# Pipelined adapters, stage changes without a clearing barrier, weights staged sooner, expert rows mixed one tile an item

## The chip, the cores and the metric

The kernel runs on one core of one Trainium2 chip. The metric is the time of one execution in microseconds (us). The median of three executions of the kernel before was 1541.19 us (1540.64 to 1543.92).

Engines are named as the profile names them: PE is TensorE (matmul), PEld its weight loads, DVE is VectorE, ACT is ScalarE, POOL is GpSimd, SP is SyncE, which here only issues transfers.

## The reference, cut to what matters

The input `x` is [4, 512, 256] float32, with a context of the same shape. Four steps are each added to `x`:

```python
x = x + attention_0(layernorm(x), ctx)      # 16 heads of 64, causal, biases
x = x + experts(layernorm(x))               # gate: 2 of 8 experts, gelu, 256 -> 1024 -> 256
x = x + attention_1(layernorm(x), ctx)      # 16 heads of 64, |i - j| <= 128, no biases
x = x + adapters(layernorm(x))

def adapters(x):                            # N = 8 adapters, H = R = 64
    base = x @ W_base + b_base
    h = relu(x @ W_enc[n] + b_enc[n])       # for each n
    recon = h @ W_dec[n] + b_dec[n]
    losses = mean((recon - x) ** 2)         # over the tokens and columns of a batch
    adp = connected_idx[argmin(losses)]     # one adapter a batch
    mid = relu(x @ W_down[adp] + b_down[adp])
    return base + mid @ W_up[adp] + b_up[adp]
```

## The kernel before

The 2,048 tokens are 16 tiles of 128 rows. They stay in SBUF as `x_sb` for the whole run. A batch is 4 tiles. Most products are made of three matmuls: each operand is split into a rounded half (`_hi`, written by ACT) and the rest (`_lo`, written by DVE, or by POOL for late weights and for `ad_h_lo`).

The stages follow one another, each as a block of its own with a program for each engine: attention 0 (`att0`), a normalisation of inputs (`in_e`), `gates`, `experts`, attention 1 (`att1`), a normalisation (`in2`) and `adapters`. A block ends when every engine has arrived at its barrier. Then `cleared_semaphores` (line 53) lets POOL drain and clear the stage's semaphores (line 63), and a second barrier of all engines follows (line 64). That happens eleven times, as the semaphores of some buffers are a scope of their own.

**Attention** (`attention`, line 425, used for both). The work is in 32 items, each one batch b and one pair of heads p from 0 to 7. Within an item, PE makes scores of four tiles (`scores`, line 1127), DVE takes the negated maximum (line 914), ACT the exponential and its sum (line 769), DVE and POOL divide by the sum (`norm_of`, line 665 on POOL), PE turns the probabilities (line 1154), ACT and DVE copy them out of the ring of PSUM banks (lines 781 and 938), PE makes probabilities x values (line 1171), and one item later the output projection (line 1199), which DVE adds to `x_sb` (line 948). The order on every engine is written out by hand. PE's order and the four PSUM banks of the ring come from one list of jobs (`queue`, line 469).

The weights come in eight units of 1,024 columns: K0, Q0, V0, V1, O0, Q1, K1, O1, in this order. They share two halves of a stage buffer, so that unit i is loaded by SP when unit i-2 has been split. The first three are split by ACT and DVE, the others by POOL (`split_unit`, line 648), V1 and O0 in item 0 and one more in each of items 1 to 3. The context rows of the next batch (`c_rows`) come behind the weights on SP's queue. At p = 1, DVE takes statistics of the finished batch (`after_batch`, line 950). POOL makes the inverse root (`root_of`, line 673) for the next batch; at p = 4 to 6 it is normalised and transposed.

In attention 1 `made` is set: the rows that the experts made come back from DRAM by indirect transfers on POOL (`gather`, line 687, two for each tile), eight for batch 0 at the stage's start and four in items 0 and 1 of a batch for the next one. DVE mixes them into `x_sb` (`mix_of`, line 955), two tiles in item 2 and two in item 3, with the aggregate of the statistics behind the last. In its prologue, batch 0 is mixed after the three weight units are split. PE makes K and four V units before the tokens are transposed.

**Experts** (`experts`, line 1393): 23 blocks of 256 rows. POOL scatters the rows with 32 indirect transfers at the start, fetches rows of normalisation scales and biases, and late weights, with 45 more, and waits at the end for the last store of results.

**Adapters** (`adapters`, line 1609). `in2` normalises and transposes all four batches behind a table of ACT. Then, for each batch, PE encodes (line 1907 to 1909, `ad_e`), ACT makes `h` and its half, POOL `h_lo` (line 1698), PE decodes into four banks (line 1954), DVE subtracts the tokens (`ad_diff`, line 1876, 64 in all), and ACT squares with a sum (line 1759). After all 16 differences of a batch, PE sums the losses, DVE chooses in twelve steps (`choose`, line 1793), and makes the chosen adapter's `down` weights as a sum over all eight, each times 0 or 1 (`add_down`, line 1816), POOL the `up` weights likewise (line 1714). One batch later PE makes base, down, up and the biases (line 1992) for it, and DVE adds them to `x_sb` (line 1896); SP stores the batch.

Of the kernel before, what the change touches and what calls it, by code (L numbers as in the profile page):

```python
# [5 lines left out]
F32 = mybir.dt.float32  # L6
# [5 lines left out]
P = 128  # L12
D = 256
KD = D // P
B = 4
# [36 lines left out]
@contextmanager  # L52
def cleared_semaphores(nc):

    made = []

    def make(name):
        made.append(nc.alloc_semaphore(name))
        return made[-1]

    yield make

    nc.clear_and_free_semaphores(made)
    nc.all_engine_barrier()  # L64


class Shared:


    def __init__(self, sb):  # L70
# [6 lines left out]
        self.bn, self.mv = sb("bn", [P, NT, 6], F32), sb("mv", [P, NT, 2], F32)  # L77
        self.spare, self.spare_used = sb("spare", [P, 16], F32), 0
# [80 lines left out]

class Adapters:  # L160


    def __init__(self, sb, sem):
        nc_ = E * DH // P
        self.enc, self.dec = sb("ad_enc", [P, KD, E * DH], F32), sb("ad_dec", [P, nc_, D], F32)
        self.base = sb("ad_base", [P, KD, D], F32)
        self.down, self.up = sb("ad_down", [P, KD, E, DH], F32), sb("ad_up", [DH, E, D], F32)
        self.vec_rows, self.b_down_rows = sb("ad_vec_rows", [2 * E + nc_, P], F32), sb("ad_b_down_rows", [E, DH], F32)

        self.bias_rows = sb("ad_bias_rows", [E + 1, D], F32)  # L170
        self.index = sb("ad_index", [P, E], mybir.dt.int32)
        self.w_loaded, self.row_loaded, self.bias_loaded, self.late_loaded = \
            (sem("ad_" + n) for n in ("w_loaded", "row_loaded", "bias_loaded", "late_loaded"))

    def load(self, sp, a):
        n_dec = 2 * E
        row = lambda t: t.rearrange("(a n) -> a n", a=1)
        for k in range(KD):
            sp.dma_start(self.enc[:, :, :].rearrange("p k (n h) -> p k n h", n=E)[:, k, :, :],
                         a["L1_ffn_W_enc"].rearrange("n (k d) h -> k d n h", k=KD)[k]).then_inc(self.w_loaded, 16)  # L180
        sp.dma_start(self.dec[:, :, :], a["L1_ffn_W_dec"].rearrange("(c m) h d -> (m h) c d", m=2)) \
            .then_inc(self.w_loaded, 16)
        sp.dma_start(self.base[:, :, :], a["L1_ffn_W_base"].rearrange("(k d) e -> d k e", k=KD)).then_inc(self.w_loaded, 16)
# [4 lines left out]
        sp.dma_start(self.b_down_rows[:, :], a["L1_ffn_b_down"]).then_inc(self.row_loaded, 16)  # L188
        sp.dma_start(self.bias_rows[E:E + 1, :], row(a["L1_ffn_b_base"])).then_inc(self.bias_loaded, 16)
# [235 lines left out]
def attention(nc, m, tag, w_dram, wo_dram, biases, blocks_of, mask, rows=None, after_loads=None, made=None):  # L425
# [74 lines left out]
    with ExitStack() as ctx:  # L500
# [81 lines left out]
        def unit_raw(i):  # L582
            if units[i][0] == O:
                return stage[:, i % STAGES, :]
# [1512 lines left out]
```

## Time and profile before

| | us |
|---|---|
| median of three executions (lowest to highest) | 1541.19 (1540.64 to 1543.92) |
| the profiled execution: its own time | 1541.94 |
| the profiled execution: its span, first to last instruction | 1540.2 |
| mean granted TensorE clock in it | 0.924 of full |

The span is what the profile divides up. The own time of the profiled execution is 1.74 us longer. A busy share is the time in which an engine executed something, over the span: PE 85%, DVE 67%, ACT 53%, POOL 30%. The clock is the share of full speed that was granted to TensorE.

### The profile page before, as it was taken

To read this page: it belongs to the slowest core of one execution; us is meant where nothing else is said; L and a number is where in the kernel's file an instruction comes from. 1 tells how busy PE (TensorE), PEld (TensorE's weight loads), DVE (VectorE), ACT (ScalarE), POOL (GpSimd) and SP (SyncE) were. 2 spreads that over 40 slices of the span, in tenths; PEclk is the share of its full clock that TensorE was granted. 3 is DMA by queue.
4 is the path that set the end of the run, shared out by engine and by line. 5 is a ranking of instruction groups with operands and counts; after the bars stand their busy time and mean duration, and the time that the engine had idled before them with its cause. 6 is when DMAs were issued, how large, how long until landed. Compare 5 with 4: busy or idle time off the path is not lost. (4 is left out here: it accounts for less than half of the span.)

```text
span 1540.2 us, 26065 instructions
## 1 busy us (share of the span) xinstructions
PE 1307.3 (85%) x8947; PEld 1068.2 (69%) x8947; DVE 1036.1 (67%) x2769; ACT 821.1 (53%) x1992; POOL 458.4 (30%) x568
## 2 busy tenths in 40 slices
PE   5899999999996039889999937799899899995886
PEld 4677777777776028789999925578678677763554
DVE  4687787787774314445555437877877877787776
ACT  4456666666662115556666524356456556655663
POOL 2633223223231430012222127423223222222352
PEclk9999999999996559999999969799999999998787
DMA  6440000000003134545566232000000000002000
GB/s 140 115 141 1 1 15 1 1 2 1 2 1 117 52 102 152 205 169 212 212 216 216 106 103 64 6 1 15 15 1 15 15 1 1 1 2 62 8 21 28
DMA packets 60666, 97.86 MB, mean 64 GB/s; under 512 B 27037, under 2 KB 50490, under 8 KB 54554
## 3 DMA queue, kind: packets, MB, share of 16 engines
q1 hardware_dynamic: 48634, 53.62, 11.3%
q0 software_dynamic: 8112, 41.91, 7.7%
q8 instruction: 74, 1.21, 0.3%
q10 hardware_dynamic: 3792, 0.67, 0.3%
q14 instruction: 54, 0.44, 0.1%
HBM read 83.86 MB, written 19.45 MB: 67 GB/s over the span
## 5 line engine op out<-in xcount | busy, mean ns | idle before, releaser
L670 POOL TENSOR_TENSOR att_probs<-att_probs,att_rsum 128x384 f32<-128x384 f32 x320 | 217.1, 700 | 584.7 <-DVE att_rsum L919 584.0
L769 ACT ACTIVATE att_probs<-att_s,att_negmax 128x256 f32<-128x256 f32 (+3 forms) x512 | 264.8, 527 | 183.4 <-DVE att_negmax L914 183.3
L1154 PE MATMUL att_ring<-ident,att_probs 128*128 128x128 f32 x1280 | 177.9, 281 | 26.4 <-DVE att_pT L938 10.0
L1594 PE MATMUL ex_y<-g_w,ex_a 128*128 128x256 f32 x736 | 190.6, 382 | 0.0
L1154 PEld LDWEIGHTS att_ring<-ident,att_probs 128*128 128x128 f32 x1280 | 137.8, 142 | 69.6 <-issue 40.3
L1496 ACT ACTIVATE ex_a<-ex_h,g_small 128x256 f32<-128x256 f32 x184 | 87.4, 475 | 179.7 <-PE ex_h L1581 177.8
L1532 DVE TENSOR_TENSOR ex_w_lo<-g_w,ex_w_hi 128x512 fp32r<-128x512 f32 x92 | 101.7, 1108 | 101.7 <-ACT ex_w_hi L1488 98.1
L1171 PE MATMUL att_ring<-att_pT,att_v 128*64 128x256 f32 (+1 forms) x1536 | 154.2, 350 | 0.0
L781 ACT ACTIVATE att_pT<-att_ring 128x512 f32<-128x512 f32 (+1 forms) x192 | 98.2, 555 | 87.5 <-PE att_ring L1154 87.5
L1581 PE MATMUL ex_h<-ex_t_hi,ex_w_hi 128*128 128x256 f32 x368 | 136.8, 372 | 2.3 <-DVE ex_t_lo L1526 2.3
L1594 PEld LDWEIGHTS ex_y<-g_w,ex_a 128*128 128x128 f32 x736 | 128.1, 192 | 10.3
L914 DVE CUSTOM_DVE_ANT_0 att_s<-att_s,causal_mask 128x512 f32<-128x512 f32 (+3 forms) x256 | 118.9, 516 | 12.6 <-PE att_s L1139 11.4
L914 DVE CUSTOM_DVE_ANT_0 att_s<-att_s,banded_mask 128x256 f32<-128x256 f32 (+1 forms) x256 | 118.7, 515 | 12.4 <-PE att_s L1139 12.3
L1171 PEld LDWEIGHTS att_ring<-att_pT,att_v 128*64 128x64 f32 x1536 | 98.8, 138 | 39.9 <-issue 1.3
L1488 ACT ACTIVATE ex_w_hi<-g_w 128x512 fp32r<-128x512 f32 x92 | 108.3, 1180 | 9.6 <-PEq L64 9.6
L938 DVE COPY att_pT<-att_ring 128x384 f32<-128x384 f32 (+2 forms) x192 | 105.2, 574 | 2.9 <-PE att_ring L1154 2.9
L1581 PE MATMUL ex_h<-ex_t_lo,ex_w_hi 128*128 128x256 f32 x368 | 105.1, 286 | 0.0
L1581 PE MATMUL ex_h<-ex_t_hi,ex_w_lo 128*128 128x256 f32 x368 | 104.9, 285 | 0.0
L1199 PE MATMUL att_ring<-att_wo_hi,att_z_hi 128*128 128x256 f32 x256 | 80.8, 316 | 27.5 <-DVE att_pT L938 24.4
L769 ACT ACTIVATION_READ_ACCUMULATOR att_probs<-att_s,att_negmax 128x1 f32 x512 | 103.8, 203 | 0.0
L1139 PE MATMUL att_s<-att_k_hi,att_q_hi 64*128 64x256 f32 (+3 forms) x512 | 96.0, 371 | 6.1 <-ACT att_probs L769 3.0
L948 DVE TENSOR_TENSOR x_sb<-x_sb,att_ring 128x512 f32<-128x512 f32 x128 | 82.1, 679 | 2.6 <-PE att_ring L1199 2.5
(305 smaller groups left out, 3072.9 us busy)
## 6 DMA issues: line engine op xcount, KB each, us to landing
g_w<-in_L_ffn_fc_w SPq DMA_DIRECT2D x16, 1024.0 KB, 5.6
ex_rows<-sent_rows SPq DMA_DIRECT2D x23, 256.0 KB, 5.9
made_rows<-ex_y SPq DMA_DIRECT2D x23, 256.0 KB, 2.4
x_sb<-in_x SPq DMA_DIRECT2D x4, 512.0 KB, 6.0
out<-x_sb SPq DMA_DIRECT2D x4, 512.0 KB, 2.9
sent_rows<-in_x SPq DMA_DIRECT2D x1, 1792.0 KB, 24.5
c_rows<-in_ctx SPq DMA_DIRECT2D x3, 512.0 KB, 6.1
g_small<-small_rows SPq DMA_DIRECT2D x8, 134.0 KB, 5.8
```

The source lines that it names most:

```text
L670: pool.tensor_tensor(prob_tile(j, h), prob_tile(j, h), rsum[:, j, h:h + 1].to_broadcast([P, width[j]]), ALU.mult).then_inc(pool_norm_ready, 1)
L769: act.activation(prob_tile(j, h), s_ps[i % 2][:, h, 0:width[j]], ACT.Exp, bias=negmax[:, j, h:h + 1], accum_out=sums[:, j, h:h + 1], scale ...
L781: act.activation(turned_into(q), turned_from(n, q), ACT.Copy).then_inc(pT_act_ready, 1)
L914: dve.tensor_tensor_reduce(tile, tile, mask[:, mask_at[j]:mask_at[j] + width[j]], -1.0, 3.0e38, ALU.add, ALU.min, accum_out=negmax[:, j, h ...
L938: dve.tensor_copy(turned_into(q), turned_from(n, q)).then_inc(pT_dve_ready, 1)
L1139: last = pe.matmul(s_ps[i % 2][:, h, 0:width[j]], q[at, n % 2, P * j:P * j + P], k[at, n % 2, cols], start=(s == 0), stop=(s == 2))
L1154: last = pe.transpose(bank_of("T", n, q)[:, P * s:P * s + P], prob_tile(j, h)[:, P * t:P * t + P], m.ident[:, :])
L1171: last = pe.matmul(bank_of("Z", n)[DH * h:DH * h + DH, 2 * P * g + c0:2 * P * g + c1], v[:, t, DH * (head + h):DH * (head + h) + DH], pT[: ...
L1488: act.activation(w1_hi[:, j % 2, :, 2 * c:2 * c + 2, :], raw1[:, j % 2, :, 2 * c:2 * c + 2, :], ACT.Copy).then_inc(w1_hi_ready, 1)
L1532: dve.tensor_tensor(w1_lo[:, j % 2, :, 2 * c:2 * c + 2, :], raw1[:, j % 2, :, 2 * c:2 * c + 2, :], as_f32(w1_hi[:, j % 2, :, 2 * c:2 * c + ...
L1581: last = pe.matmul(h_ps[n % 4][:, 0:BLOCK], w[:, j % 2, k, s, :], t[:, j % 2, k, :], start=(k == 0 and i == 0), stop=(k == KD - 1 and i == 2))
L1594: last = pe.matmul(y_ps[j % 2][:, i, :], a_sb[:, n % RING, cols], raw2[:, j % 2, s, :], start=(s == 0 and i == 0), stop=(s == NF - 1), ski ...
```

## The change

The diff has six parts.

1. Stages. `stage_semaphores` only collects semaphores. `clear_past` clears the past stages' semaphores on POOL at the start of the next, and no barrier follows. One barrier is at the very end.
2. `Kept`, a stage buffer that outlives a stage. SP loads attention 1's K0 and Q0 into it while the experts run, and the adapters' `enc` and `dec` into it in attention 1.
3. Weights in attention. V1 and O0 are staged in the two halves of the probabilities' buffer, loaded right behind the first units, and split by POOL in the prologue. The three that follow are split in items 0, 1 and 2. ACT's first exponential waits for the first two splits. The statistics of a finished batch move to p = 6, those of the next batch of attention 0 to p = 0.
4. Attention 1's rows. The gathers of batch 0 are issued at the end of the experts' block, ahead of its exit. Later ones are issued one tile an item, and mixed one tile an item, at p = 0 to 3 (for batch 1: one, one and two in p = 1, 2, 3). In the prologue, the transposes and Q come ahead of the V units.
5. Adapters. `in2` is gone; POOL makes the inverse root, and tokens are normalised and transposed a batch at a time (DVE for batch 0, POOL for the others). PE's work is one list over a ring of five banks: within the differences of batch b, batch b+1 is transposed and encoded, and batch b-1 gets its loss sum, choice, base, down and, at the end, up. Two differences are squared in one activation of 1,024 columns. The choice has six steps. The chosen weights and biases come by five indirect transfers, and POOL adds both biases to `x_sb`.
6. Table loads. The experts' block ends with the table of Exp, and attention 1 ends without one.

```diff
-def cleared_semaphores(nc):
+def stage_semaphores(nc, past):
     yield make
-    nc.clear_and_free_semaphores(made)
-    nc.all_engine_barrier()
+    past.extend(made)
+def clear_past(nc, past):
+    if past:
+        nc.clear_and_free_semaphores(list(past))
+    past.clear()
...
     units = [(K, 0), (Q, 0), (V, 0), (V, 1), (O, 0), (Q, 1), (K, 1), (O, 1)]
+    STATISTICS_AT, AFTER_AT = 0, NP - 2
+    STAGED = [0, 1, 0, 2, 3, 1, 0, 1]
+    holder = {i: max([e for e in range(i) if STAGED[e] == STAGED[i]], default=None) for i in range(len(units))}
+    def mixed_at(b, p):
+        if b == 1:
+            return {1: [0], 2: [1], 3: [2, 3]}.get(p, [])
+        return [p] if p < TPB else []
...
+        def staged(i):
+            return stage[:, STAGED[i], :] if STAGED[i] < 2 else probs[:, STAGED[i] - 2, 0:KD * SIDE]
...
-                load_unit(0)
-                load_unit(1)
-                load_unit(2)
+                if not returning:
+                    load_unit(0)
+                    load_unit(1)
+                for i in (3, 4, 2):
+                    load_unit(i)
...
+                if first:
+                    root_of(0)
+                    split_unit(3)
+                else:
+                    split_unit(3)
+                    root_of(0)
+                split_unit(4)
                 if returning:
-                    gather(0, range(TPB))
-                root_of(0)
+                    gather(1, 0)
+                    gather(1, 1)
                 for n in range(N):
...
-                        if n == 0 and i == pool_norms[0]:
-                            split_unit(3)
-                    if n == 0:
-                        split_unit(4)
...
-                    elif n < len(units) - 4:
-                        split_unit(n + 4)
-                    if returning and b + 1 < B and p in GATHER_AT:
-                        gather(b + 1, range(2 * GATHER_AT.index(p), 2 * GATHER_AT.index(p) + 2))
+                    if n < 3:
+                        split_unit(n + 5)
+                    if returning:
+                        if b + 1 < B and p + 2 < TPB:
+                            gather(b + 1, p + 2)
+                        elif b + 2 < B and p >= NP - 2:
+                            gather(b + 2, p - NP + 2)
...
+                    if n == 0 and i == 0:
+                        act.wait_ge(unit_pool, 2)
...
                 if returning:
                     unit_lo_of(0)
+                    unit_lo_of(1)
+                    for t in range(TPB):
+                        mix_of(0, t)
+                    aggregate(0)
                     k_of(0)
-                    unit_lo_of(1)
-                    unit_lo_of(2)
-                    mix_of(0, range(TPB))
...
-                    if p == 1 and b >= 1:
+                    if p == AFTER_AT and b >= 1:
                         after_batch(b - 1)
...
+                    if j == 2:
+                        load_units(sp)
...
                 pool.wait_ge(y_stored[1], 16 * (NBLOCK // 2))
+                for t in range(TPB):
+                    back.gather(pool, m, 0, t)
...
+                for b in range(B + 1):
+                    if b + 1 < B:
+                        u_of(b + 1)
+                    if b >= 1:
+                        fetch(b - 1)
+                    for ch in range(NC):
+                        if b + 1 < B:
+                            h_lo_of(b + 1, ch)
+                        if b >= 1 and ch == 1:
+                            bias_of(b - 1)
+                def fetch(b):
+                    pool.wait_ge(chosen, b + 1)
+                    ge(pool, sd_ready, b)
+                    for k in range(KD):
+                        pool.indirect_dma_start(sel_down[:, k, :], None, down_dram, at(k)).then_inc(down_fetched, 16)
+                    ge(pool, row_ready, b)
+                    pool.indirect_dma_start(sel_bu[:, :], None, b_up_dram, at(3)).then_inc(bu_fetched, 16)
...
+                    pool.indirect_dma_start(sel_up[:, :], None, up_dram, at(2, HD)).then_inc(up_fetched, 16)
...
+                for b in range(B):
+                    for i in range(PAIRS):
+                        difference(b, i)
+                        if b >= 1 and i == 2:
+                            choose(b - 1)
+                        if b + 1 < B and i in (3, 4):
+                            ut_of(b + 1, i - 3)
+                        if b >= 1 and i == 4:
+                            halves_down(b - 1)
+                        if b >= 1 and i == 5:
+                            halves_up(b - 1)
+                        if b >= 1 and i == 6:
+                            middle(b - 1)
                     if b >= 1:
+                        add_out(b - 1)
...
+                for b in range(B):
+                    more = b + 1 < B
+                    for i in range(PAIRS):
+                        decode(b, i)
+                        if b >= 1 and i == 1:
+                            sum_losses(b - 1)
+                        if more and i in (2, 3):
+                            ut_of(b + 1, i - 2)
+                        if b >= 1 and i in (3, 4):
+                            base_of(b - 1, i - 3)
+                        if more and i >= 4:
+                            encode(b + 1, i - 4)
+                        if b >= 1 and i == 5:
+                            down_of(b - 1)
                     if b >= 1:
+                        up_of(b - 1)
...
```

## Rows read from the trace of the kernel before

**Rows 1.** The page: busy time by engine, and TensorE's granted clock in 40 slices.

```profile
PE 1307.3 (85%) x8947; PEld 1068.2 (69%) x8947; DVE 1036.1 (67%) x2769; ACT 821.1 (53%) x1992; POOL 458.4 (30%) x568
...
PEclk9999999999996559999999969799999999998787
```

**Rows 2.** Windows by stage: length; busy PE, PEld, DVE, ACT, POOL; clock; DMA share; GB/s.

```profile
895.50:1391.90 496.40, 435.45 (x3168) 344.18 (x3168) 380.13 (x1167) 267.12 (x751) 161.78 (x175) 0.94 0.06 18
...
1391.90:1405.70 13.80, 6.45 (x32) 4.57 (x33) 10.49 (x27) 8.54 (x17) 5.28 (x5) 0.75 0.77 173
```

**Rows 3.** Line 63, clears at stage ends: count, then duration in ns min/median/max.

```profile
L63 POOLq EVENT_SEMAPHORE_RANGE_CLEAR  x11: 44/92/329, 472.5 to 1539.9; - x11
```

**Rows 4.** Windows of attention 0: batches 0 and 1, item 2, item 7.

```profile
25.50:145.00 119.50, 108.52 (x768) 84.41 (x766) 86.88 (x256) 67.99 (x189) 58.33 (x68) 0.96 0.31 87
145.00:253.70 108.70, 105.14 (x804) 83.30 (x802) 86.16 (x270) 67.66 (x188) 32.26 (x53) 1.00 0.02 6
55.30:74.10 18.80, 13.51 (x80) 9.32 (x80) 10.36 (x32) 8.09 (x23) 7.53 (x10) 0.82 0.58 131
131.90:145.00 13.10, 12.87 (x102) 10.20 (x100) 9.88 (x31) 8.24 (x23) 5.74 (x10) 1.00 0.00 1
```

**Rows 5.** Waits in item 2 of attention 0: total us, times, longest.

```profile
PE att_ring L1111 <- DMA c_rows<-in_ctx: 4.3, 1, 4.3
```

**Rows 6.** Lines 693, 1421 and 605: gathers and POOL's drains at two exits.

```profile
L693 POOL DMA_INDIRECT att_back<-made_rows,slot x32: 943/949/1464, 896.1 to 1196.2; - x32
...
DMA to landing us min/median/max: 2.7/2.9/4.6
...
L1421 POOLq DRAIN  x1: 6350/6350/6350, 887.9 to 887.9; - x1
...
L605 POOLq DRAIN  x2: 862/2604/4346, 460.9 to 1377.8; - x2
```

**Rows 7.** Window of attention 1's prologue, and line 960, the first mixing operation.

```profile
895.50:925.40 29.90, 15.86 (x54) 11.26 (x56) 13.60 (x33) 9.43 (x13) 9.14 (x9) 0.64 0.39 123
...
L960 DVE SCALAR_TENSOR_TENSOR x_sb<-att_back,weight,x_sb x16: 470/475/479, 908.5 to 1223.4; 128x256 f32<-128x256 f32 x16
```

**Rows 8.** Lines 1814 and 663: two-input operations on DVE and POOL.

```profile
L1814 DVE TENSOR_TENSOR ad_bd_terms<-ad_b_down,ad_pick_row x4: 158/647/1137, 1435.2 to 1523.7; 64x8 f32<-64x8 f32 x4
...
L663 POOL TENSOR_TENSOR att_w_lo<-att_stage,att_w_hi x6: 2342/2380/2415, 36.2 to 969.5; 128x1024 fp32r<-128x1024 f32 x6
```

**Rows 9.** Windows of attention 1: batches 0 and 1, items 3, 7 and 11.

```profile
925.40:1052.70 127.30, 106.54 (x738) 83.48 (x735) 97.95 (x276) 63.48 (x183) 57.69 (x52) 0.91 0.07 22
1052.70:1168.10 115.40, 106.97 (x795) 85.11 (x793) 90.89 (x293) 65.32 (x186) 34.56 (x41) 0.97 0.04 10
974.80:996.80 22.00, 15.75 (x99) 12.28 (x98) 16.76 (x44) 8.16 (x23) 7.42 (x6) 0.81 0.00 1
1040.10:1052.70 12.60, 12.60 (x99) 10.09 (x98) 9.94 (x33) 8.06 (x23) 3.23 (x4) 1.00 0.01 1
1095.10:1112.40 17.30, 14.47 (x98) 11.38 (x98) 13.05 (x44) 8.16 (x23) 3.23 (x4) 0.90 0.01 1
```

**Rows 10.** Windows of the adapters, cut at the batches' first differences and the last.

```profile
1405.70:1416.70 11.00, 9.28 (x36) 6.90 (x38) 5.89 (x13) 4.79 (x8) 4.44 (x5) 0.72 0.01 1
1416.70:1437.30 20.60, 14.79 (x81) 8.94 (x77) 17.81 (x32) 16.95 (x42) 5.66 (x6) 1.00 0.00 1
1468.60:1499.60 31.00, 24.77 (x129) 17.29 (x125) 23.37 (x47) 18.05 (x43) 15.20 (x20) 0.83 0.05 18
1499.60:1514.40 14.80, 9.34 (x48) 5.71 (x45) 14.31 (x26) 10.85 (x30) 11.15 (x16) 0.77 0.01 2
1514.40:1540.20 25.80, 16.83 (x97) 13.90 (x95) 14.37 (x42) 3.50 (x7) 0.00 (x0) 0.76 0.12 41
```

**Rows 11.** Lines 1759 and 1698 in the adapters: squares on ACT, subtraction on POOL.

```profile
L1759 ACT ACTIVATE ad_square<-ad_diff x64: 629/631/634, 1417.5 to 1514.5; 128x512 f32<-128x512 f32 x64
...
L1698 POOL TENSOR_TENSOR ad_h_lo<-ad_h,ad_h_hi x16: 1272/1292/1325, 1412.2 to 1499.4; 128x512 fp32r<-128x512 f32 x16
```

More of the change, by code:

```diff
@@ new lines, with __init__, gather, wait @@
+class Returned:
+    def __init__(self, sb, sem, made):
+        self.rows, self.made = sb("back", [P, 2, TPB, D], F32), made
+        self.gathered = [sem(f"gathered{t}") for t in range(TPB)]
+    def gather(self, pool, m, b, t):
+        tile = TPB * b + t
+        for choice in range(2):
+            pool.indirect_dma_start(self.rows[:, choice, t, :], None, self.made,
+                                    bass.IndirectOffsetOnAxis(ap=m.slot[:, choice, tile:tile + 1], axis=0)) \
+                .then_inc(self.gathered[t], 16)
+    def wait(self, eng, b, t):
+        eng.wait_ge(self.gathered[t], 32 * (b + 1))
@@ L801, in _ @@
                     unit_hi_of(2)
-                    for unit in range(TPB):
-                        v_of(unit)
                     ut_of(0, 0)
@@ L813, in _ @@
                 q_of(0)
+                if returning:
+                    for unit in range(TPB):
+                        v_of(unit)
                 for n in range(N):
@@ L838, in _ @@
                 z_of(N - 1)
-                load_table(act, m, ACT.Sqrt)
+                if first:
+                    load_table(act, m, ACT.Sqrt)
             @block.vector
@@ L1209, in _ @@
                     k_of(0)
-                    for unit in range(TPB):
-                        v_of(unit)
                 ut_of(0, 0)
@@ L1216, in _ @@
                 q_of(0)
+                if returning:
+                    for unit in range(TPB):
+                        v_of(unit)
                 for n in range(N):
@@ L1389, in _, with experts @@
                 last.then_inc(ranked, 1)
-def experts(nc, m, g):
+def experts(nc, m, g, back, load_units):
     RING = 4
@@ L1674, in _ @@
             def _(sp):
+                w.load(sp, a)
                 for b in range(B):
@@ L1763, in _ @@
                     if b >= 1:
                         middle(b - 1)
+                    if more:
+                        h_of(b + 1, 2)
+                    squares(b, 3)
+                    if more:
+                        h_of(b + 1, 3)
+                middle(B - 1)
             @block.vector
@@ new lines, in encode @@
+                def encode(b, ch):
+                    wait_bank_free(pe, "E", b, ch)
+                    if ch == 0:
+                        pe.wait_ge(ut_ready, 2 * b + 2)
+                        if b == 0:
+                            pe.wait_ge(w_ready, 1)
+                    f = slice(P * ch, P * ch + P)
+                    for k in range(KD):
+                        last = three(bank_of("E", b, ch)[:, :], enc_hi[:, k, f], enc_lo[:, k, f],
+                                     uT_hi[:, k, tokens(b)], uT_lo[:, k, tokens(b)], k == 0, k == KD - 1)
+                    last.then_inc(enc_done, 1)
```

811 lines of the change are left out of this document (430 added, 381 removed).

## The prediction

> **What bounds the kernel now.** I read the page's busy shares and slices first, then the windows by stage. The profiled execution took 1541.94 us: its span of 1540.2 and 1.74 around it. PE is busy 85%, and its clock line is at full speed in the attentions and lower where engines wait for one another [rows 1]. The last third, which holds the most edits, is attention 1 at 496.4 us and the two stages after it, 13.8 and 134.5 [rows 2]. So the kernel is bound by PE in a steady attention item and by chains elsewhere: prologues, stage ends, the first batch of each attention, the adapters. A saving counts in full only in a chain.
>
> **Stage ends.** Each stage ends in a barrier, POOL's drain and clear, and a second barrier. The clears take 44 to 329 ns [rows 3]; with the drain ahead and the barrier behind I put each at 0.3 to 0.6 us, an estimate, for eleven times. The new code keeps one clear on POOL at each start, beside other engines' first work. Where POOL's first work is late anyway, that costs nothing; its cover is a load or a table. If it is not covered, half comes back. I take the three stage changes ahead of the experts, with four clears, together at -1.7, attention 1's exit -0.8, the final clears -0.8.
>
> **Attention 0.** An undisturbed item, the last of batch 0, takes 13.1 us. Batch 0 took 119.5, which is 14.7 above 8 x 13.1; batch 1 took 108.7, 3.9 above, and batch 2 as much [rows 4]. In batch 0, item 2 has PE waiting 4.3 us for the next batch's context rows, at clock 0.82 [rows 4, 5]. That load sits on SP's queue behind the last weight unit, which waits for a half of the stage buffer. With units V1 and O0 staged in the probabilities' buffer and split in the prologue, the last unit waits for an earlier split, and the rows are issued some 12 us sooner. POOL also gets rid of two splits between its norms. I credit -10 of 14.7 (4.3 stall, 5 lost to the low clock and the late norms behind splits, 0.7 other), and -1.9 in batches 1 and 2, as statistics now sit in an item of less work. Bounds: 0.5 and 1.1 of this. What is next late is PE itself. Taken: **-13.4** (-6 to -16). ScalarE's first exponentials now wait until POOL has split both units; the splits end before the first maximum, so nothing is queued behind it; if not, ScalarE's work behind it is late by up to one split, 4.3 us, and PE's turns with it.
>
> **Experts to attention 1.** The eight gathers of batch 0 come ahead of the experts' exit. A gather is 949 ns on POOL and 0.3 to the next, so 8 take 10.1 us. They come after the last store has landed, where all other engines are idle. POOL's drain at this exit took 6350 ns behind 77 indirect transfers; at an attention's exit, behind 32, up to 4346 [rows 6]. The difference, 2.0 over 45, makes about 0.04 a transfer; 6350 over 77 makes 0.08. Eight more thus add 0.3 to 0.7, and from below nothing. I take +0.6. Against it, attention 1's second barrier and clear, about 0.9, are gone. SP's loads of K0 and Q0, 0.5 MB each, go out at block 2 ahead of the rows of a later block, which SP fetches two blocks early; that cover is some 30 us, and without it one block is late by a landing, about 6. Start of attention 1: **+9.8** (+5 if the drain hides part of the transfers, +12).
>
> **Prologue of attention 1.** Before, 29.9 us from start to the first maximum [rows 7]. Its K and Q weights are now in SBUF, which saves the loads and a table load, and the rows have come, so the mix starts 3.5 us in (a rounding and two subtractions, over 1 us each, an estimate) instead of 13.0 (the first mixing operation is at 908.5). From that mix to the first maximum, at 925.4, it was 16.9, with the V units covered under the mix and the root; now they stand behind Q, ahead of scores: 24 matmuls, at the 15.86 us for 54 of this prologue [rows 7] 7.0, of which I take 6.5 as the clock can only rise. That makes 26.9. VectorE's eight mixing operations at 0.475 [rows 7] and the subtractions run while POOL splits V1, and each reads two SBUF tensors. The rows show what that can cost: a tiny VectorE operation with two SBUF inputs lasted 158 ns alone and 1137 beside POOL's work [rows 8]. A split is two operations, the second of 2.4 us [rows 8], some 4.3 together. The price is between nothing and these 4.3; I take 2. The prologue: 28.9, **-1.0** (-3 to +2). The Trainium skill speaks against this change here: GPSIMD Engine Reference, section Specifications, has VectorE and GpSimd share their SBUF interfaces, with contention where VectorE's instruction has two SBUF inputs. By its rule the whole of the split would be added, a prologue of 31.2; without it, 26.9.
>
> **Items of attention 1.** Steady 12.6. Batch 0 took 127.3, or 26 above; batch 1 115.4, 14.2 above, of which one item with two mixed tiles and the aggregate took 17.3 at clock 0.90; the worst item of batch 0 took 22.0 at clock 0.81 [rows 9]. In batch 0 POOL had five splits and eight gathers between its norms. Now three splits and one or two gathers an item remain, and the mixing is 1, 1 and 2 tiles in items 1 to 3. A mixed tile costs VectorE about 1.34 (two operations of 0.475, its statistics and the waits between), wherever it stands, and before an item end that VectorE holds is lost 1 to 1. So moving saves only where the same work now fits beside PE. Batch 0 -13 (-8 to -20), batch 1 -2.5, batch 2 -1.2, batch 3 -1 (statistics at an item of less work): **-17.7**. What is behind: the norms wait for VectorE's sums, and PE's turns for the norms. Each gather on POOL (1.26) stands ahead of the next item's norm, but POOL is busy only 3.2 of 12.6 us, so it fits.
>
> **Adapters.** Before, from the last normalisation stage's start to the first difference 13.8 + 11.0 = 24.8 us; batch 0 to 1: 20.6, then 31.3 and 31.0 (the second is shown); last batch's differences 14.8; tail to the end 25.8, of which 21.1 to the last addition [rows 2, 10]. In the 31 us, PE is busy 25 at clock 0.83, DVE 23.4, ACT 18, POOL 15 [rows 10]; some 15 us of it run with no difference at all, as the choice, the encoding and the base follow in a chain. New:
> - Start: the weights are there, the stage barrier is gone, only batch 0 is normalised first: I estimate 18.9 to the first difference, -5.9.
> - A period cannot be under its busiest engine. PE: 25, less some 2 for the bias matmuls, is 23 at that clock, less if the clock rises. ACT: 8 squares of 1024 columns (631 ns for 512, so some 1.3 with the read: 10), eight activations for h at 0.69 (5.5), four copies of transposed tokens and the middle's two of the same size (4), rounding: about 21. POOL: four h subtractions at 1.29 (5.2), five gathers (6.3), four normalisations and five bias additions of half that subtraction's size, 0.8 to 1.3 each (9): 20.5 [rows 6, 11]. All of them 20 to 23, in one in-order ring. I take 24.5 for the two middle periods (-13.3 together), 17 for the first (-3.6), and 18 for the last batch's (+3.2), as it now carries the previous batch's output as well.
> - Gathers in place of sums over eight adapters: VectorE reaches the halves two pairs after the choice, some 6 us on, when the first two have cost 2 x 1.26 and 2.9 to land; the fifth lands at 9.2, so VectorE may wait 1 us, and PE's down step and everything behind it as long.
> - Tail: choice of six steps, 1.3; gather and landing 5.4; down, middle, up, addition and the store: 16.6 to the last addition instead of 21.1, -4.5.
> Together **-24.1** (-12 to -33).
>
> **Sum.** -1.7 - 13.4 + 9.8 - 1.0 - 17.7 - 0.8 - 24.1 - 0.8 = -49.7 against the profiled 1541.94, so 1492.2. The median of the runs is 1541.19, 0.75 lower; so I say 1491.5.
>
> **Rivals.**
> - The adapters' pipeline does not hold (0.20): POOL, with gathers behind normalisation and bias additions, is late with h, and VectorE waits for gathers in order, so that periods stay near 30. For: POOL is at 20 in this queue, and a gather takes 2.9 us to land. Against: 5.5 us under the period before. Two periods at 30 give +11: 1502.
> - More overlap than I credit (0.17): periods 21.5 (-6), batch 0 of attention 1 within 6 us of steady (-7), attention 0's whole excess gone (-3), barrier drain shorter (-3): 1472. For: all engines are under 23 in the adapters.
> - VectorE is held by POOL (0.08): the two-input operations of [rows 8] meet splits in both prologues and gathers in items. 11 items x 2 mixing operations x 0.3 (a third of the longest delay there) = 6.6, the full split in the prologue 2.3: +9, 1500.5. Against: before, the mixing operations kept 470 to 479 ns, beside gathers too [rows 7]. This is the rule of the Trainium skill named above (GPSIMD Engine Reference, Specifications).
> - Opposite side (0.03): in attention 1 one mixed tile in each of many items keeps VectorE late at every item's end, PE pauses, and its clock falls to the 1.2 GHz level for part of each of 21 loaded items. Between clock 1.00 and 0.90 an item grew from 12.6 to 17.3 with two tiles in it. To eat 50 us, 21 items must each lose 2.4 more than I put; at 12.1 us of PE work an item that is a clock 0.20 lower than forecast, about 0.75. At 0.65 they lose 3.6 each, 76: 1568. Against: before, with two tiles and the aggregate in an item the clock fell to 0.90 and no lower [rows 9].
> - It changes nothing (0.02): the adapters' gain is eaten by the +9.8 and no item gets shorter: 1540.
>
> **How the numbers follow.** The forecast itself has 0.50 and its own range 1480 to 1501. With the two large rivals, 1472 and 1502, and the unknown costs' bounds, the range is 1468 to 1514. Within 0.2% (3 us, about what a measurement of this kernel can tell from no change) 0.02, slower 0.03, faster 0.95.
>
> **What would show it.** Stage windows: attention 0 shorter by 13, first gather near 888 and attention 1 starting 8 us later than before relative to the last store; no wait of PE for context rows; batch windows of 114 in both first batches; periods of differences of 24 to 25 at a clock above 0.9; squares 64 before, 32 after; tail under 21. The prediction is wrong if the periods stay near 30, if the drain behind the gathers grows by several us, or if items of attention 1 show clocks under 0.9.

## The result and the profile after

The changed kernel took 1531.73 us (median of nine executions, 1529.53 to 1537.15) against 1541.09 for the kernel before in the same sessions: a ratio of 0.9938 (0.9924 to 0.9951). It is faster, but by 0.6% only: 9.4 us where 49.7 were forecast, and outside the range of 1468 to 1514. The profiled execution took 1530.32 us, with a span of 1528.6. Against the 1541.94 of before that is -11.6, and this is the sum that the steps below are held against.

The page after, the same two lines as [rows 1]:

```profile
PE 1292.5 (85%) x8910; PEld 1059.4 (69%) x8910; DVE 1010.9 (66%) x2687; ACT 808.0 (53%) x1922; POOL 476.2 (31%) x578
...
PEclk9999999999996559999999958899999999998897
```

The shares are the same. Where the time went shows only in windows. This first fence is of the kernel before, attention 0 from its start to the first maximum; the second is of the changed kernel: the same stretch, batches 0 and 1 of attention 0 (as in [rows 4]), attention 1's prologue (as in [rows 7]), and its batches 0 and 1 (as in [rows 9]). The columns are those of [rows 2].

```profile
0.00:25.50 25.50, 10.15 (x38) 7.71 (x40) 11.74 (x27) 7.97 (x11) 3.74 (x16) 1.00 0.94 194
```

```profile
0.00:32.40 32.40, 10.56 (x36) 7.45 (x38) 19.13 (x27) 7.97 (x11) 13.08 (x20) 0.93 0.96 199
32.40:141.90 109.50, 105.08 (x768) 82.76 (x768) 81.89 (x256) 68.18 (x189) 49.89 (x64) 0.99 0.28 81
141.90:248.70 106.80, 104.62 (x804) 83.42 (x802) 85.88 (x270) 67.56 (x188) 32.15 (x53) 1.00 0.02 6
899.90:934.10 34.20, 15.30 (x54) 11.22 (x56) 21.09 (x33) 7.81 (x11) 13.94 (x9) 0.57 0.29 92
934.10:1055.30 121.20, 104.77 (x738) 82.42 (x735) 95.25 (x276) 63.62 (x184) 48.49 (x47) 0.93 0.08 21
1055.30:1168.00 112.70, 104.17 (x796) 82.83 (x794) 91.10 (x293) 65.03 (x186) 34.84 (x42) 1.00 0.04 11
```

Read VectorE's column in the first rows. It did 27 operations before and 27 after, in 11.74 us before and 19.13 after. The same operations have become 7.4 us longer, and the first maximum came 6.9 us later. In attention 1's prologue the 33 operations of VectorE took 13.60 us before [rows 7] and 21.09 after. The added time is inside the operations, and not in waits on semaphores.

The timeline of VectorE in attention 1's prologue of the changed kernel (start, duration, line, operation; `x2` means that the duration is that of two together), and POOL's of the same stretch:

```profile
903.34 0.48 DVE L1029 SCALAR_TENSOR_TENSOR x_sb<-back,weight,x_sb 128x256 f32<-128x256 f32 x1
903.85 2.12 DVE L1032 SCALAR_TENSOR_TENSOR x_sb<-back,weight,x_sb 128x256 f32<-128x256 f32 x1
906.00 0.43 DVE L1035 BATCH_NORM_STATS2 bn<-x_sb 128x6 f32<-128x256 f32 x1
906.35 2.10 DVE L1029 SCALAR_TENSOR_TENSOR x_sb<-back,weight,x_sb 128x256 f32<-128x256 f32 x1
908.49 0.48 DVE L1032 SCALAR_TENSOR_TENSOR x_sb<-back,weight,x_sb 128x256 f32<-128x256 f32 x1
...
913.94 1.86 DVE L935 TENSOR_TENSOR att_t<-att_r 128x4 f32<-128x4 f32 x1 [0.56 <-POOL att_r L740]
915.84 0.16 DVE L936 TENSOR_TENSOR att_t<-att_t,att_veps 128x4 f32<-128x4 f32 x1
916.03 2.20 DVE L937 TENSOR_SCALAR att_t<-att_t 128x4 f32<-128x4 f32 x1
```

```profile
903.79 1.89 POOL L725 TENSOR_TENSOR att_w_hi<-att_probs,consts 128x1024 fp32r<-128x1024 f32 x1 [11.10 <-DMA att_probs<-in_L_xattn_Wv]
905.77 2.40 POOL L727 TENSOR_TENSOR att_w_lo<-att_probs,att_w_hi 128x1024 fp32r<-128x1024 f32 x1
912.87 1.04 POOL L740 TENSOR_TENSOR att_r<-att_veps,consts 128x4 f32<-128x4 f32 x1 [4.70 <-DVE att_veps L929]
913.90 1.88 POOL L725 TENSOR_TENSOR att_wo_hi<-att_probs,consts 128x1024 fp32r<-128x1024 f32 x1
915.86 2.35 POOL L727 TENSOR_TENSOR att_wo_lo<-att_probs,att_wo_hi 128x1024 fp32r<-128x1024 f32 x1
```

Each of POOL's four split operations has one operation of VectorE beside it that ends with it: a mixing operation of 0.48 lasts 2.12, the next 2.10, an operation on four columns 1.86 instead of 0.16, another 2.20. Together 1.64 + 1.63 + 1.70 + 2.03 = 7.0 us, on the chain that leads to the first maximum. The statistics (L1035), also VectorE on SBUF, keep their 0.43 beside the same POOL operation. The page SBUF — State Buffer of the Trainium skill, section SBUF: two separate sides, calls the pair of ports that the two engines share an exclusive lock, held for a whole instruction; these rows agree, with VectorE's operation ending within 0.3 us of POOL's.

Attention 0 shows the same, in these three rows of VectorE beside POOL's four operations from 16.01 to 25.51:

```profile
16.00 4.46 DVE L945 TENSOR_SCALAR att_u<-x_sb,mv,att_rstd 128x256 f32<-128x256 f32 x2 [1.21 <-PE att_ring L1184]
...
20.39 2.91 DVE L921 SCALAR_TENSOR_TENSOR att_w_lo<-att_stage,att_w_hi 128x1024 fp32r<-128x1024 f32 x1
...
23.23 2.32 DVE L1071 TENSOR_SCALAR att_bias_q<-att_bias 128x8 f32<-128x8 f32 x1
```

Where POOL does not split beside them, in e1, they take 0.73, 1.22 and 0.17: together 7.6 us less.

The adapters after: start to first difference, batches 0 to 3 cut at their first differences, and the tail, against [rows 2, 10]; and the waits of the second period.

```profile
1392.60:1412.20 19.60, 11.17 (x45) 8.47 (x45) 10.42 (x24) 9.44 (x15) 10.12 (x14) 0.74 0.07 21
1412.20:1434.70 22.50, 18.01 (x78) 11.37 (x80) 12.31 (x20) 14.20 (x25) 7.49 (x7) 0.77 0.00 1
1434.70:1462.40 27.70, 22.86 (x130) 15.77 (x126) 16.85 (x32) 18.92 (x34) 18.73 (x19) 0.94 0.05 11
1462.40:1488.90 26.50, 22.35 (x125) 16.04 (x124) 16.80 (x33) 17.21 (x30) 18.64 (x19) 0.94 0.11 31
1488.90:1506.40 17.50, 13.39 (x78) 9.15 (x78) 14.05 (x29) 8.71 (x15) 9.75 (x12) 0.89 0.16 46
1506.40:1528.60 22.20, 10.85 (x49) 9.21 (x48) 6.57 (x15) 2.89 (x6) 8.83 (x10) 0.65 0.19 59
```

```profile
PE ad_ring L2089 <- POOL ad_u L1807: 3.2, 2, 3.0
...
DVE x_sb L2032 <- POOL x_sb L1841: 1.9, 1, 1.9
```

PE's transposes of the next batch wait for POOL's normalised tokens. POOL has them behind the previous batch's bias additions and two subtractions for `h`.

### The profile page after: what moved, and what is told of

It is laid out like the page before. It is cut to its first block and busy times, and to the rows that moved or that the text cites. A ratio compares the mean times of both kernels' runs of the same rounds, so it can differ in the third digit from the quotient of the medians.

```text
span 1528.6 us, 25646 instructions
## 1 busy us (share of the span) xinstructions
PE 1292.5 (85%) x8910; PEld 1059.4 (69%) x8910; DVE 1010.9 (66%) x2687; ACT 808.0 (53%) x1922; POOL 476.2 (31%) x578
## 5 line engine op out<-in xcount | busy, mean ns | idle before, releaser
L983 DVE CUSTOM_DVE_ANT_0 att_s<-att_s,banded_mask 128x256 f32<-128x256 f32 (+1 forms) x256 | 118.7, 515 | 16.5 <-PE att_s L1212 16.4
L983 DVE CUSTOM_DVE_ANT_0 att_s<-att_s,causal_mask 128x512 f32<-128x512 f32 (+3 forms) x256 | 118.9, 516 | 13.6 <-PE att_s L1212 12.4
L1272 PE MATMUL att_ring<-att_wo_hi,att_z_hi 128*128 128x256 f32 x256 | 81.3, 318 | 27.2 <-DVE att_pT L1007 24.1
```

The source lines that it names most:

```text
L983: dve.tensor_tensor_reduce(tile, tile, mask[:, mask_at[j]:mask_at[j] + width[j]], -1.0, 3.0e38, ALU.add, ALU.min, accum_out=negmax[:, j, h ...
```

## The experiments

All are edits of the changed kernel. "Before" in each ratio is the kernel before, in the same session.

**e1: the prologue's two splits by ScalarE and VectorE.** V1 and O0 are rounded by ScalarE (some 1.06 us each) and subtracted by VectorE (1.22) behind its first q, where it waits for scores; load order and staging stay.

```diff
-    EARLY = 3
+    EARLY = 5
...
-                if first:
-                    root_of(0)
-                    split_unit(3)
-                else:
-                    split_unit(3)
-                    root_of(0)
-                split_unit(4)
+                root_of(0)
...
                 q_of(0)
+                unit_lo_of(3)
+                unit_lo_of(4)
```

> The changed kernel, but V1 and O0 are split in the prologues by ScalarE and VectorE (VectorE behind its first q, where it waits for scores) and not by POOL. Theory (POOL's splits hold VectorE's operations that read SBUF): the first maximum of attention 0 comes back from 32.4 to some 26, attention 1's prologue from 34.2 to some 27.5, item 0 of attention 0 from 16.7 to 13.5; the whole is 13 to 17 us under the changed kernel (about 1516). Rival (the prologues are late because the loads of V1 and O0 stand ahead of the next unit): only item 0's wait for the splits goes, 3 us, and the first maxima stay.

Measured: 1520.77 us, a ratio of 0.9848 (0.9832 to 0.9865). Against the changed kernel's 0.9938 that is 14 us, and 10.1 in the spans of the profiled executions. Attention 0's start to first maximum, and attention 1's prologue:

```profile
0.00:26.20 26.20, 10.03 (x43) 7.64 (x44) 13.79 (x29) 9.76 (x13) 3.75 (x16) 1.00 1.13 229
...
891.90:919.20 27.30, 15.47 (x54) 11.35 (x56) 16.29 (x35) 9.71 (x13) 4.94 (x5) 0.65 0.35 116
```

26.2 instead of 32.4, and 27.3 instead of 34.2. VectorE does two operations more and is busy 5.3 and 4.8 us less. The theory holds for both prologues. Item 0 of attention 0 took 15.3 us where 13.5 was expected. In the profiled executions the total fell short of the 13 to 17 expected: batch 0 of attention 1 took 124.0 instead of 121.2, with the same code in it. With the same three splits on POOL it took 123.0 to 124.0 in e1, e4, e5, e7 and e8, and 121.2 in the changed kernel alone, so differences under 3 us are not read from it.

**e3: POOL waits.** The load order of the changed kernel, but POOL's splits begin when VectorE has its first q.

```diff
-                if first:
-                    root_of(0)
-                    split_unit(3)
-                else:
-                    split_unit(3)
-                    root_of(0)
+                root_of(0)
+                pool.wait_ge(unit_dve, 3)
+                pool.wait_ge(q_ready, 1)
+                split_unit(3)
                 split_unit(4)
```

> The changed kernel with its load order, but POOL begins the two prologue splits only when VectorE has its first q ready. Theory (POOL holds VectorE): first maximum of attention 0 at 25 to 26 and attention 1's prologue at 27 to 28, then the first exponential waits some 7 to 9 us for the splits, so that the total is within 3 us of the changed kernel. Rival (load order): the first maxima stay at 32 and 34 us, and the total is 12 us or more longer.

Measured, in one execution: 1529.82 us.

```profile
0.00:26.10 26.10, 9.94 (x36) 7.71 (x38) 11.67 (x28) 7.87 (x11) 5.39 (x17) 0.96 1.13 229
897.20:923.90 26.70, 14.96 (x54) 10.96 (x56) 13.95 (x32) 7.80 (x11) 6.37 (x4) 0.60 0.29 99
```

Both first maxima come back while V1 and O0 are still loaded first. So neither the load order nor PE's new order was the cause, but that the two engines worked side by side. The gain is given back to the first exponential, which waits for the splits: item 0 of attention 0 took 22.2 us instead of 16.7, that of attention 1 14.8 instead of 12.4. As expected, the total stayed within 3 us of the changed kernel's.

**e2: the old staging and splits**, with all the rest of the change.

```diff
-    STAGED = [0, 1, 0, 2, 3, 1, 0, 1]
+    STAGED = [0, 1, 0, 1, 0, 1, 0, 1]
...
                         norm_of(n, i)
-                    if n < 3:
-                        split_unit(n + 5)
+                        if n == 0 and i == pool_norms[0]:
+                            split_unit(3)
+                    if n < 4:
+                        split_unit(n + 4)
```

> The changed kernel with the weight units loaded, staged and split by POOL as before, in items 0 to 4, and without the wait of the first exponential. Both theories: first maxima of 25.5 and a prologue of 27 in attention 1 (-7 and -7), item 0 of attention 0 -3, and the items of both first batches as slow as before (+13 and +6): within 4 us of the changed kernel. If the early staging is a net gain, this run is slower than it by over 4; if it is a net loss, faster.

Measured: 1535.73 us, a ratio of 0.9951 (0.9934 to 0.9968). Batch 0 of attention 0, the prologue of attention 1 and its batch 0:

```profile
25.50:144.90 119.40, 108.92 (x768) 84.97 (x766) 86.38 (x256) 68.14 (x189) 58.01 (x68) 0.96 0.30 87
...
900.80:928.00 27.20, 15.45 (x54) 11.34 (x55) 14.00 (x32) 7.77 (x11) 4.93 (x5) 0.65 0.24 78
928.00:1058.20 130.20, 108.47 (x738) 85.12 (x737) 99.86 (x276) 63.34 (x184) 56.86 (x51) 0.90 0.09 27
```

The early staging is worth -9.9 in batch 0 of attention 0 (109.5 against 119.4) and -9.0 in that of attention 1 (121.2 against 130.2), and costs +6.9 and +7.0 in the prologues: of 18.9 us, 5.0 are left in the profiled executions. By the ratios, 0.9951 against 0.9938, it is 2, with overlapping intervals, so that the totals alone do not tell the early staging from no gain. The windows do.

**e6: no split on POOL at all.** e1, with Q1, K1 and O1 also split by ScalarE and VectorE, in items 0, 1 and 2.

```diff
-    EARLY = 5
+    EARLY = 8
...
+                    if n < 3:
+                        unit_lo_of(n + 5)
                     max_of(n, 2)
```

> The kernel of e1, with the last three weight units (Q1, K1, O1) split by ScalarE and VectorE too, in items 0, 1 and 2, none by POOL. Theory (POOL's splits hold VectorE's norms, 3.9 us in each of items 1 and 2 of attention 1, against 1.2 for a split by VectorE itself): items 1 and 2 of attention 1 fall from 17.6 and 19.9 to 15 to 17, the whole 4 to 7 us shorter than e1. Rival (VectorE is the bound of these items and its own split costs the same): within 2 us of e1.

Measured: 1515.81 us, a ratio of 0.9834 (0.9796 to 0.9872), which overlaps e1's: the median is 5.0 under e1's, 2 by the ratios, so that the reading is from the windows. Batch 0 of attention 0 and of attention 1:

```profile
26.30:141.20 114.90, 106.81 (x761) 84.41 (x761) 85.11 (x259) 70.72 (x192) 35.78 (x57) 0.96 0.28 81
...
923.50:1039.20 115.70, 103.89 (x739) 81.85 (x736) 89.83 (x280) 65.80 (x186) 35.68 (x40) 0.94 0.08 22
```

In attention 1, batch 0 falls from 124.0 to 115.7, and VectorE is busy 5.4 us less though it does four operations more. The rows of VectorE's norms in item 1 say why: first before the change, then in the changed kernel, then in e6 (count, busy us, mean ns).

```profile
L926 DVE TENSOR_SCALAR att_probs<-att_probs,att_rsum 128x256 f32<-128x256 f32 x4 | 4.5, 1166 | 0.1
```

```profile
L995 DVE TENSOR_SCALAR att_probs<-att_probs,att_rsum 128x256 f32<-128x256 f32 x4 | 5.2, 1334 | 0.1
```

```profile
L993 DVE TENSOR_SCALAR att_probs<-att_probs,att_rsum 128x256 f32<-128x256 f32 x5 | 1.7, 382 | 0.1
```

1334 is a mean of two kinds. In the changed kernel's item 1, two of the four norms took 0.81 us together, and the other two 4.36, beside a split:

```profile
957.97 4.36 DVE L995 TENSOR_SCALAR att_probs<-att_probs,att_rsum 128x256 f32<-128x256 f32 x2
```

```profile
957.80 1.89 POOL L725 TENSOR_TENSOR att_w_hi<-kept_stage,consts 128x1024 fp32r<-128x1024 f32 x1
959.77 2.41 POOL L727 TENSOR_TENSOR att_w_lo<-kept_stage,att_w_hi 128x1024 fp32r<-128x1024 f32 x1
```

Alone, two norms take 0.70, so a split costs VectorE 3.7 us there. POOL's own norms in this item began 0.85 and 0.96 us after POOL was free, when VectorE had their sums, so a late POOL was not what held the item. In attention 0 e6's edit made batch 0 longer, 114.9 against e1's 108.0: items 0 to 2 took 17.6, 14.0 and 16.5 instead of 15.3, 12.5 and 13.5. There a split by ScalarE and VectorE costs more than it frees; which of the two engines makes it so was not tried.

**e5: the gathers at attention 1's start.** e1, with the first eight gathers there and not ahead of the experts' exit.

```diff
                 pool.wait_ge(y_stored[1], 16 * (NBLOCK // 2))
-                for t in range(TPB):
-                    back.gather(pool, m, 0, t)
...
+                for t in range(TPB):
+                    back.gather(pool, m, 0, t)
                 root_of(0)
```

> The kernel of e1 (splits by ScalarE and VectorE), but attention 1's first eight gathers are issued at that stage's start, as before the change, and not ahead of the experts' exit. Theory: the exit's drain falls from 7.0 to 6.4 us and attention 1 starts 10.6 us sooner after the last store; in the prologue the last rows land 13 us in, so that it grows from 27.3 to 32 or 33: 4 to 6 us shorter than e1. Rival (the drain covers the gathers' own landing, so that moving them does not shorten the exit by more than the prologue grows): within 2 us of e1.

Measured: 1515.96 us, a ratio of 0.9839 (0.9801 to 0.9877). The median is 4.8 under e1's, 1.4 by the ratios, whose intervals overlap; the span of the profiled execution, the fastest of four from 1513.5 to 1521.5, is 6.7 under. So the size is read from the trace. POOL's drain at the experts' exit, in the changed kernel and in e5, and e5's prologue:

```profile
L1497 POOLq DRAIN  x1: 16933/16933/16933, 882.8 to 882.8; - x1
```

```profile
L1500 POOLq DRAIN  x1: 6350/6350/6350, 873.7 to 873.7; - x1
...
880.10:914.10 34.00, 14.72 (x52) 10.76 (x54) 16.36 (x34) 9.64 (x13) 13.62 (x13) 0.58 0.38 124
```

POOL's sequencer reaches the drain at once and is held 16.93 us, of which the gathers' execution is 10 and the drain behind them 7.0. The exit is 10.6 shorter in e5, the prologue 6.7 longer. The first maximum comes some 4 us sooner: the exit is as expected, and the prologue is 1 us over the 32 to 33 expected.

**e7: statistics as before** (`STATISTICS_AT, AFTER_AT = 1, 1`), **and e8: mixing in pairs** (`return {2: [0, 1], 3: [2, 3]}.get(p, [])`).

> The changed kernel, with the statistics of a finished batch back at p = 1, and of the next batch of attention 0 at p = 1. Theory (moving them to p = 6 and p = 0 gave the -1.9 of batches 1 and 2 of attention 0, and cost the end of the last batch): batches 1 and 2 of attention 0 take 108.7 again instead of 106.8, and from the last batch's first maximum to the stage's end it is 3.0 us less in attention 0 and 1.7 less in attention 1. Rival: the ends stay, and come from something else.

> The changed kernel, with two tiles mixed in item 2 and two in item 3 of a batch, as before the change (gathers still one tile an item). Theory (one tile an item lets VectorE's added work fit beside PE): items 3 and 4 of batch 1 grow back from 14.6 and 14.1 to some 17 and 15.5, item 1 falls from 14.0, batches 1 and 2 take 1 to 3 us more. Rival (added work at an item's end costs one to one wherever it stands): batches of the same length within 0.5 us.

Measured, in one execution each: 1538.37 and 1539.11 us. Batch 1 of attention 0 in e7, and batch 1 of attention 1 in e8:

```profile
142.70:251.40 108.70, 105.11 (x804) 83.30 (x802) 86.15 (x270) 67.62 (x188) 32.24 (x53) 1.00 0.02 6
```

```profile
1058.10:1173.60 115.50, 106.52 (x794) 85.17 (x793) 91.15 (x293) 65.26 (x186) 34.78 (x42) 0.97 0.04 11
```

Each gives back what the edit had won: 106.8 to 108.7 in e7. In e8 batch 1 took 115.5 against 112.7 in the changed kernel, but 114.2 to 114.4 in five runs with the same code there; batch 2 took 115.7 against 112.4 to 112.7 in all of these, and this is what shows it. One tile an item works, in the batches that have no splits. The ends of both stages came back whole in e7: from the last batch's first maximum to its statistics 109.4 us in attention 0 (112.1 in the changed kernel) and 108.8 in attention 1 (111.5), 2.7 each where 3.0 and 1.7 were expected. Up to the last item's maximum 1.2 of this is seen in attention 0, and next to nothing in attention 1. What comes behind varied between two lengths, 1.6 to 2.6 us apart, in kernels with the same code there (short in e2's attention 0, and in attention 1 of e6, e8 and e9), so that this part stays open.

**e4: VectorE normalises in the adapters.** The line taken out is POOL's, the one put in VectorE's.

```diff
-                    if b + 1 < B:
-                        u_of(b + 1)
...
+                    if b + 2 < B:
+                        u_of(b + 2)
                     if b >= 1:
                         add_out(b - 1)
```

> The changed kernel, but in the adapters VectorE normalises the next batch (four operations of some 0.4 us, ahead of its wait for POOL's biases) and not POOL (4.8 us). Theory (POOL's queue, with u behind the bias additions and the last h, makes PE wait 3.2 and 2.0 us for u and everything behind): periods of differences of 27.7 and 26.5 fall to 24 to 25, the whole 5 to 8 us shorter than the changed kernel. Rival (the in-order ring of PE is the bound, POOL only seems late): within 2 us.

Measured: 1530.08 us, a ratio of 0.9919 (0.9896 to 0.9941), which overlaps the changed kernel's. In the trace the second and third period:

```profile
1437.00:1462.60 25.60, 21.66 (x130) 14.95 (x126) 19.94 (x36) 18.61 (x34) 15.34 (x15) 1.00 0.05 12
1462.60:1486.70 24.10, 21.89 (x122) 15.29 (x122) 16.65 (x32) 17.09 (x30) 12.47 (x14) 0.93 0.12 34
```

27.7 and 26.5 have become 25.6 and 24.1, -4.5 together, but the first period grew from 22.5 to 24.2 with the clock at 0.65. In all, 2.5 us between the first and the last difference: POOL's queue was the cause in the middle periods, and the expected 5 to 8 in the total did not come. In e9, with the same edit, the first period was 22.1 and the sum of all four 89.2, which is 5.0 under the changed kernel's 94.2.

**e9: the corrections together, and e10.** e9 has e1's splits in attention 0, e6's in attention 1, e5's gathers and e4's normalisation. e10 also moves the bias additions to VectorE.

```diff
-    EARLY = 3
+    EARLY = 8 if returning else 5
```

> The corrections together, each where its run spoke for it: in attention 0 V1 and O0 are split by ScalarE and VectorE and the last three units by POOL (e1, as e6 made attention 0's items longer); in attention 1 all units by ScalarE and VectorE (e6, items of batch 0 at 116); the first gathers at attention 1's start (e5); VectorE normalises in the adapters (e4). If the gains add up (-8.3 and -1.6 of e6 in attention 1, -5 of e5, -2.5 of e4 on e1's 1520.8): 1503 to 1506. Rival (they share their waits, above all e5 and e6 in attention 1's prologue, where VectorE waits for rows while it splits): 1508 to 1512.

> The kernel of e9, with the adapters' bias additions (five operations of 128x256 a batch) on VectorE behind its middle step and not on POOL. Theory (POOL's last h subtractions stand behind the biases, and VectorE's last addition waits 1.9 us for them, once a batch): periods fall by 1 to 2 us, and the tail by 1: 4 to 6 us shorter than e9. Rival (VectorE takes 2 us more a batch for them and is as much on the path as POOL): within 2 us of e9.

Measured: e9 1500.99 us (1499.52 to 1506.42), a ratio of 0.9748 (0.9724 to 0.9771); e10 1503.75, 0.9759 (0.9736 to 0.9782). The gains of e9 add up and a little more than the 1503 to 1506 expected: its median is 41 us under that of the kernel before and 31 under that of the changed one (39 and 29 by the ratios). Its prologue of attention 1, batch 0, and two periods of the adapters:

```profile
881.00:914.70 33.70, 14.92 (x54) 10.92 (x55) 16.36 (x34) 9.50 (x13) 13.55 (x13) 0.58 0.38 125
914.70:1030.50 115.80, 103.97 (x738) 81.94 (x737) 89.80 (x279) 65.94 (x187) 35.70 (x40) 0.94 0.08 22
...
1408.20:1433.70 25.50, 21.61 (x130) 14.90 (x126) 19.84 (x36) 18.59 (x34) 15.32 (x15) 1.00 0.05 11
1433.70:1457.80 24.10, 21.92 (x122) 15.17 (x122) 16.64 (x32) 17.10 (x30) 12.47 (x14) 0.93 0.12 34
```

e10 is 2.8 us over e9 by the medians and 1.7 by the ratios, with overlapping intervals, where 4 to 6 less were expected; from the first to the last difference it took 94.0 us against e9's 89.2. The biases are not worth moving: its rival held, that VectorE is as much on the path as POOL.

## Why the prediction was wrong

Step by step, in the profiled executions (forecast, then measured):

| step | forecast | measured |
|---|---|---|
| stage changes ahead of the experts | -1.7 | -1.1 |
| attention 0, start to first maximum | 0 | +6.9 |
| attention 0, batch 0 | -10 | -10.0 |
| attention 0, batches 1 and 2 | -3.8 | -3.7 |
| attention 0, last batch and end | 0 | +2.9 |
| experts' exit to attention 1's start | +9.8 | +9.4 |
| attention 1's prologue | -1.0 | +4.3 |
| attention 1, batch 0 | -13 | -6.1 |
| attention 1, batches 1 and 2 | -3.7 | -3.7 |
| attention 1, last batch and end | -1 | +2.6 |
| attention 1's exit | -0.8 | -0.7 |
| adapters, with the final clears | -24.9 | -12.4 |
| sum | -50.1 | -11.6 |

The prediction's own sum was -49.7, as it took -13.4 for attention 0 where its two terms make -13.8. Of the 38.5 us between the two columns, 12.2 are in the prologues, 6.9 in batch 0 of attention 1, 12.5 in the adapters and 6.5 in the last batches' ends.

- **The step that failed is the price of POOL's splits beside VectorE.** The prediction had the mechanism, with its row [rows 8], and priced it in attention 1's prologue at 2 us between bounds of 0 and 4.3. It was 7.0: both splits lay on the chain, not one, and each of their operations held one of VectorE's (e1, e3). The rest of the term was right: without splits beside it the prologue took 26.7 to 27.3 (e3, e2, e1), and the prediction had 26.9. In attention 0 it was not priced at all: the text asked only whether the splits end before the first maximum, and not what they do to VectorE on its way there. That is +6.9 on a sum that had 0.
- **The same lock was on the path of batch 0 of attention 1.** The prediction put that batch's loss on splits and gathers between POOL's norms, and credited -13. The three splits that stayed on POOL went on holding VectorE's norms, 2.1 us in item 0 and 3.7 in items 1 and 2. e6, which takes them away, brings -11.6 in all (127.3 to 115.7), near what was credited. As a rival it had 0.08 and a price of 9 us, but for mixing operations, which outside the prologue kept 468 to 485 ns, and not for norms. The -6.1 has some luck in it too: 121.2 was taken once, and 123.0 to 124.0 in e1, e4, e5, e7 and e8, with the same splits. The prediction weighed the rule of the Trainium skill on this (GPSIMD Engine Reference, Specifications) at a prologue of 31.2, against 28.9 taken; the trace agrees with the rule and goes beyond that sum, with 34.2, as the second split was left out of it too.
- **The adapters: half of the gain.** The busiest-engine bound was right (PE 22.9 and 22.4 busy in the periods) and the pipeline held, but two terms were mis-sized. The middle periods were 27.7 and 26.5, not 24.5: POOL's sum of 20.5 was near (18.7), but its order was not looked at, with the next batch's tokens behind biases and `h`, and PE waiting 3.2 us for them; e4 gives 25.6 and 24.1. The first period was put at 17 against PE's own 18.0 of work in it, and was 22.5; what holds it above 18.0, no run shows. The window of before that it was compared with had been cut 0.9 us early (21.5, not 20.6, and the next 30.4). The start (-5.2 of -5.9) and the last batch (+2.6 of +3.2) were near; the tail, with the clears, gave -3.6 of -5.3.
- **Right:** the stall for context rows and all of batch 0 in attention 0 (item 2 fell from 18.8 to 13.5, item 3 from 18.2 to 14.5); the later statistics (e7) in batches 1 and 2; one tile an item (e8) where no split is about; the gathers with 10.1 us and 0.6 for the drain (16.93 against 6.35), which e5's trace shows to be a loss of some 4 us where they were put.
- The last batches' ends, +2.9 and +2.6, were put at 0 and -1. In one execution with the old statistics (e7) both were gone, but kernels with the new ones also showed short ends. So only the 1.2 ahead of attention 0's last maximum is put down to the statistics; the rest is open.

## What to carry to other kernels

Before work is moved onto an idle engine, ask what it does to the engine beside it, operation by operation, and look at the durations of the neighbour's operations and not only at waits: a busy sum that grows with the same count is the sign. The four GpSimd operations of two weight splits cost VectorE a delay each, of up to their own length, in each prologue, and moving them to ScalarE and VectorE, though VectorE had more to do, was worth 10 to 14 us. A bound by the busiest engine gives a period only if the order in each queue has been walked through as well.

## What the runs showed of the hardware

- Which operations of VectorE are held beside a POOL operation on SBUF: two-input ones (0.48 to 2.12), and also those with one tensor input and a scalar for each partition, from SBUF to SBUF (`TENSOR_SCALAR`, 4.36 us for two norms that take 0.70 alone, 0.17 to 2.20 on four columns). Batch statistics kept 0.43. The maxima and copies that read PSUM kept their durations. Beside indirect transfers on POOL nothing of this was seen: the mixing operations kept 468 to 485 ns.
- POOL is held by VectorE as well: in attention 0's prologue its last split operation took 3.21 us beside VectorE's subtraction, where 2.34 to 2.42 is usual.
- A drain behind indirect transfers on POOL took 6.35 us with 77 of them in the block and 7.0 with 85, which is 0.08 for each more.
- Gains of under 3 us do not add up in the kernel's total: with the same code, batch 0 of attention 1 took 121.2 to 124.0.
